# Opened PSUM sums for residual rows, a halved product and reordered powers at the end of an attention block

**Profiler page.** How to read it: one execution, slowest core, us unless ns; L and a number is a source line. 1 busy time by engine, 2 the same in 40 slices (tenths; PEclk the granted TensorE clock), 3 DMA queues, 4 the chain that set the end, 5 groups by cost and what they waited for, 6 DMA issues and landing times.

```text
span 155.2 us, 3246 instructions
## 1 busy us (share of the span) xinstructions
PE 145.1 (94%) x1091; PEld 132.1 (85%) x1091; DVE 121.4 (78%) x356; ACT 77.3 (50%) x206; POOL 85.6 (55%) x84
## 2 busy tenths in 40 slices
PE   7998898999999879999999999999999999999950
PEld 2797697999999638989999979999999999979830
DVE  0088989988965789999486567999999999895771
ACT  2224960215504989980412326677777777741030
POOL 3073799799999984006777600254544455560230
PEclk9999999999999999999999999999999999999995
DMA  4999999995970004502992149999899994104303
GB/s 158 286 396 412 295 214 270 209 124 102 184 127 2 0 0 101 106 0 33 340 347 90 54 120 320 405 361 346 293 326 309 319 314 162 38 34 136 121 0 118
DMA packets 19764, 29.37 MB, mean 189 GB/s; under 512 B 4854, under 2 KB 14198, under 8 KB 19748
## 3 DMA queue, kind: packets, MB, share of 16 engines
q1 hardware_dynamic: 16984, 21.69, 44.6%
q0 software_dynamic: 1840, 6.31, 17.5%
q10 hardware_dynamic: 924, 1.17, 2.5%
HBM read 19.94 MB, written 5.28 MB: 163 GB/s over the span
## 4 chain that ended last, share of the span: by engine, by line
PE 69%; DVE 13%; ACT 7%; POOL 7%; issue 2%; DVEq 0%; POOLq 0%
PE psum L760 17%; PE psum L788 13%; PE psum L802 12%; PE psum L910 4%; PE psum L578 4%; POOL wu_l L495 3%; PE psum L544 3%; PE psum L649 2%; DVE prod L355 2%; PE psum L775 2%; DVE es L1275 2%; DVE pv L364 1%; POOL rstd L444 1%; PE psum L843 1%; ACT x L977 1%
## 5 line engine op out<-in xcount | busy, mean ns | idle before, releaser
L529 POOL DMA_INDIRECT ys_rows<-yb,xid x22 | 21.1, 961 | 25.2 <-ACT yb L1175 25.2
L1165 ACT ACTIVATE wu<-psum,wring 128x128 f32<-128x128 f32 x92 | 26.0, 371 | 11.3 <-PE psum L788 11.3
L1462 DVE SCALAR_TENSOR_TENSOR tb<-psum,wring,wu 128x128 f32<-128x128 f32 x92 | 25.9, 344 | 0.8
L802 PE MATMUL psum<-wring,tb 128*128 128x128 f32 x184 | 24.6, 276 | 0.2 <-DVE tb L1462 0.2
L788 PE MATMUL psum<-xTb,wring 128*128 128x128 f32 x184 | 24.3, 275 | 0.1
L802 PEld LDWEIGHTS psum<-wring,tb 128*128 128x128 f32 x184 | 22.4, 192 | 1.1 <-DVE tb L1462 1.0
L788 PEld LDWEIGHTS psum<-xTb,wring 128*128 128x128 f32 x184 | 22.4, 192 | 0.3 <-issue 0.3
L519 POOL DMA_INDIRECT xs_rows<-xT_s,slot x14 | 13.8, 989 | 14.6 <-DVE slot L1395 10.6
L364 POOL TENSOR_TENSOR pv<-es,vt 128x896 f32<-128x896 f32 (+3 forms) x5 | 16.5, 3410 | 1.2 <-DVE es L1275 1.2
L760 PE MATMUL psum<-dsf_h,wu_h 128*128 128x384 f32 (+1 forms) x48 | 11.6, 352 | 0.0
L666 PE MATMUL psum<-ident_s,pv 128*128 128x128 f32 x98 | 11.3, 272 | 0.0
(11 more groups left out here) (186 smaller groups left out, 285.5 us busy)
## 6 DMA issues: line engine op xcount, KB each, us to landing
wring<-wexp SPq DMA_DIRECT2D x23, 514.0 KB, 4.8
wu<-raw POOLq DMA_DIRECT2D x2, 1536.0 KB, 11.7
raw<-wsh SPq DMA_DIRECT2D x2, 768.0 KB, 9.2
xs_rows<-zero_s SPq DMA_DIRECT2D x1, 1472.0 KB, 15.9
ys_rows<-zero_s SPq DMA_DIRECT2D x1, 896.0 KB, 17.6
xT_s<-xT SPq DMA_DIRECT2D x2, 384.0 KB, 5.5
wu<-wsh SPq DMA_DIRECT2D x1, 768.0 KB, 7.7
wu<-wu_h POOLq DMA_DIRECT2D x1, 768.0 KB, 5.7
```

The costliest lines, as they stand in the source:

```text
L529: pool.indirect_dma_start(ys_dram, bass.IndirectOffsetOnAxis(ap=xid[:, j:j + 1], axis=0), yb[:, j % NY, :], None)\
L802: ins = mm(y_ps(j), tb[:, j % NTT, c, :], wring[:, j % NR, W2 + c * P:W2 + (c + 1) * P], start=(c == 0), stop=(c == HC - 1))
L1165: ins = A(eb[:, j % NEB, c, :], ps[U_BANKS[j % NU]][:, c * P:(c + 1) * P], ACT.Exp, bias=wring[:, j % NR, B1 + c:B1 + c + 1])
L1462: ins = V.scalar_tensor_tensor(tb[:, j % NTT, c, :], ps[U_BANKS[j % NU]][:, c * P:(c + 1) * P], wring[:, j % NR, B1 + c:B1 + c + 1], eb[:, ...
```

**Timings so far.**

- time, median of 3 (lowest to highest): 157.82 us (157.49 to 158.56)
- profiled execution: own time, span: 157.07 us, 155.2 us
- granted TensorE clock, mean: 0.989
- TensorE matmul busy: 145.1 us, 94%
- VectorE busy: 121.4 us, 78%
- GpSimd busy: 85.6 us, 55%
- ScalarE busy: 77.3 us, 50%
- chain that ended last: TensorE 69%, VectorE 13%, ScalarE 7%, GpSimd 7%

**Task.**

```python
h = tok(x)                                 # (64, 14, 128) tokens, 896 rows in 7 tiles of 128
a = layernorm(h)
q, k, v = a @ Wq.T + bq, a @ Wk.T + bk, a @ Wv.T + bv      # each reshaped to (512, 14, 16)
attn = softmax(einsum('bqd,bkd->bqk', q, k) * 0.25)        # 512 small 14 x 14 matrices
out = einsum('bqk,bkd->bqd', attn, v).reshape(B, L, D) @ Wo.T + bo + a
h = h + layernorm(out) * gamma + beta
x3 = layernorm(h)                          # then: router convolution, shared convolution (9 taps),
h = h + ffn(x3)                            # top 2 of 10 experts, and a last layernorm
```

**Change tried.** Six PSUM banks' sums (three for the projection, "o", three for the second residual, "h") are opened by a bf16 product of ones, after which ScalarE writes the residual rows over the sum, and TensorE adds the bias and the products to them. Head 2's product is made in two halves, and four of its sixteen slices are transposed before head 1's scores go back. The reciprocals of heads 2 and 3 are written to PSUM. The second projection is issued after the first of head 3's three parts; `inv_std` calls stand earlier in GpSimd's order, two `outer_low` calls later; ScalarE's order is changed to match.

```diff
+ROW_ORDER = (("o", 1), ("o", 0), ("h", 0), ("h", 1), ("o", 2), ("h", 2))
...
+            inv_std(1, 0)
             pool.wait_ge(S("wu_h_done"), 2)
             outer_low(0, 0)
             outer_low(0, 1)
-            inv_std(1, 0)
+            inv_std(1, 1)
             outer_low(0, 2)
+            inv_std(1, 2)
             outer_low(1, 0)
-            inv_std(1, 1)
-            outer_low(1, 1)
-            inv_std(1, 2)
-            outer_low(1, 2)
             for k in range(len(GROUPS)):
                 inv_std(2, k)
+            for g in (1, 2):
+                outer_low(1, g)
...
+            def open_sums(kind, k):
+                bank, n = {"o": O_BANKS, "h": H2_BANKS}[kind][k], len(LN_GROUPS[k])
+                mm(ps[bank][:, 0:n * D], ones_b[:], ones_b[:].rearrange("p (o d) -> p o d", o=1).broadcast_to([P, n, P]), start=True, stop=False)\
+                    .then_inc(S("opened"), 1)
+            def bias_in(kind, k):
+                bank, n = {"o": O_BANKS, "h": H2_BANKS}[kind][k], len(LN_GROUPS[k])
+                pe.wait_ge(S("rows_in"), ROW_ORDER.index((kind, k)) + 1)
+                bias_row({"o": 3, "h": 4}[kind], ps[bank][:, 0:n * D], LN_GROUPS[k], False)
...
             score_columns(1, (0, DH), True)
+            pe.wait_ge(S("prod2"), 1)
+            score_columns(2, (0, 4), False)
             pe.wait_ge(S("q_done"), 1)
             scores_back(1)
-            pe.wait_ge(S("prod2"), 1)
-            score_columns(2, (0, DH), True)
+            score_columns(2, (4, DH // 2), False)
+            pe.wait_ge(S("prod2"), 2)
+            score_columns(2, QK_HALVES[1], True)
+            pe.wait_ge(S("k_done"), 3)
+            open_sums("o", 1)
...
-            pe.wait_ge(S("sub_done"), 3)
-            residual_and_bias(0)
-            pe.wait_ge(S("k_done"), 3)
-            residual_and_bias(1)
-            for part in range(2):
-                pe.wait_ge(S(f"pv1_{part}"), 1)
-                contexts((1, 2), PV_PARTS[1][part], part == 1)
+            pe.wait_ge(S("es_done"), 3)
+            open_sums("o", 0)
+            open_sums("h", 0)
+            bias_in("o", 1)
+            pe.wait_ge(S("pv1_0"), 1)
+            contexts((1, 2), PV_PARTS[1][0], False)
+            pe.wait_ge(S("pv1_1"), 1)
+            contexts((1, 2), PV_PARTS[1][1], True)
+            bias_in("o", 0)
             pe.wait_ge(S("pv2_0"), 1)
             contexts((3, 4), PV_PARTS[2][0], False)
             attention_out(0)
+            pe.wait_ge(S("es_done"), 4)
+            open_sums("h", 1)
             pe.wait_ge(S("pv2_1"), 1)
             contexts((3, 4), PV_PARTS[2][1], True)
-            for part in (0, 1):
-                pe.wait_ge(S(f"pv3_{part}"), 1)
-                contexts((5, 6), PV_PARTS[3][part], False)
+            pe.wait_ge(S("pv3_0"), 1)
+            contexts((5, 6), PV_PARTS[3][0], False)
+            attention_out(1)
+            open_sums("o", 2)
+            pe.wait_ge(S("pv3_1"), 1)
+            contexts((5, 6), PV_PARTS[3][1], False)
+            open_sums("h", 2)
             pe.wait_ge(S("pv3_2"), 1)
             contexts((5, 6), PV_PARTS[3][2], True)
-            attention_out(1)
-            residual_and_bias(2)
+            bias_in("o", 2)
+            for k in range(len(LN_GROUPS)):
+                bias_in("h", k)
             attention_out(2)
-            for bank, tiles in zip(H2_BANKS, LN_GROUPS):
-                residual(bank, h, tiles)
-                bias_row(4, ps[bank][:, 0:len(tiles) * D], tiles, False)
+            for tiles in LN_GROUPS:
...
+            def rows_in(kind, k):
+                act.wait_ge(S("opened"), ROW_ORDER.index((kind, k)) + 1)
+                bank, src = {"o": (O_BANKS[k], x1), "h": (H2_BANKS[k], h)}[kind]
+                sl = slice(LN_GROUPS[k][0], LN_GROUPS[k][-1] + 1)
+                A(tiles3(ps[bank], len(LN_GROUPS[k])), src[:, sl, :], ACT.Copy).then_inc(S("rows_in"), 1)
...
             score_rows(2)
+            rows_in("o", 1)
             exps(2)
             score_rows(3)
             act.wait_ge(S("ld_outer"), 32)
             A(wu_h[:, 0], raw02[:, 0], ACT.Copy).then_inc(S("wu_h_done"), 1)
+            rows_in("o", 0)
+            rows_in("h", 0)
             exps(3)
             A(wu_h[:, 3], raw02[:, 1], ACT.Copy).then_inc(S("wu_h_done"), 1)
+            context_rows(0)
             act.wait_ge(S("ld_rc"), 32)
             A(wrc1_h[:], wrc1_s[:], ACT.Copy).then_inc(S("rch_done"), 1)
-            context_rows(0)
+            rows_in("h", 1)
             context_rows(1)
...
             diagonals(0)
+            rows_in("o", 2)
+            rows_in("h", 2)
             context_rows(2)
             diagonals(1)
-            act.wait_ge(S("wu_sum"), 32)
-            A(wu_h[:, 1], wu12[:, 0], ACT.Copy).then_inc(S("wu_h_done"), 1)
-            diagonals(2)
...
-            act.wait_ge(S("wu_l_pool"), 3)
-            for a in (0, T + 2):
-                A(xp[:, a:a + 2], ...).then_inc(S("xp_zero"), 1)
+            act.wait_ge(S("wu_sum"), 32)
+            A(wu_h[:, 1], wu12[:, 0], ACT.Copy).then_inc(S("wu_h_done"), 1)
+            diagonals(2)
             A(wu_h[:, 2], wu12[:, 1], ACT.Copy, scale=-1.0).then_inc(S("wu_h_done"), 1)
...
                 link(V.tensor_reduce(sden[:, h, :], weight(h), AX.X, ALU.add))
-                link(V.reciprocal(sden[:, h, :], sden[:, h, :]))
-                V.tensor_tensor(weight(h), weight(h), sden[:, h, :].rearrange("p (r o) -> p r o", o=1).broadcast_to([P, T, T]),
+                inverse = ps[S_BANK[h]][:, SS + 4:SS + 4 + T] if h >= 2 else sden[:, h, :]
+                link(V.reciprocal(inverse, sden[:, h, :]))
+                V.tensor_tensor(weight(h), weight(h), inverse.rearrange("p (r o) -> p r o", o=1).broadcast_to([P, T, T]),
                                 ALU.mult).then_inc(S("es_done"), 1)
...
-            product_qk(V, 2).then_inc(S("prod2"), 1)
+            for half in QK_HALVES:
+                product_qk(V, 2, *half).then_inc(S("prod2"), 1)
...
             for k in (1, 2):
                 dve.wait_ge(S("o_mm"), k + 1)
                 ln_stats(1, o_ps, k)
-            for k in (1, 2):
                 scaled_less_mean(k)
```

More of the change, by code:

```diff
@@ L673, in residual @@
                 mm(ps[bank][:, 0:len(tiles) * D], ident_s[:], src[:, tiles[0]:tiles[-1] + 1, :], start=True, stop=False)
-            def residual_and_bias(k):
-                residual(O_BANKS[k], x1, LN_GROUPS[k])
-                bias_row(3, ps[O_BANKS[k]][:, 0:len(LN_GROUPS[k]) * D], LN_GROUPS[k], False)
             def attention_out(k):
@@ L1073, in _ @@
             A(both[:, NT, :], zero_s[:, 0:E], ACT.Copy).then_inc(S("zeroed"), 1)
-            act.wait_ge(S("wu_l_pool"), 3)
-            for a in (0, T + 2):
-                A(xp[:, a:a + 2], zero_s[:].rearrange("p (t b) -> p t b", b=B), ACT.Copy).then_inc(S("xp_zero"), 1)
+            act.wait_ge(S("wu_sum"), 32)
+            A(wu_h[:, 1], wu12[:, 0], ACT.Copy).then_inc(S("wu_h_done"), 1)
+            diagonals(2)
             A(wu_h[:, 2], wu12[:, 1], ACT.Copy, scale=-1.0).then_inc(S("wu_h_done"), 1)
@@ L1083, in _ @@
                 A(by_tile(xh[:])[:, tile_range(2, k)], tile_columns(k), ACT.Copy).then_inc(S("xh_done"), 1)
+            act.wait_ge(S("wu_l_pool"), 3)
+            for a in (0, T + 2):
+                A(xp[:, a:a + 2], zero_s[:].rearrange("p (t b) -> p t b", b=B), ACT.Copy).then_inc(S("xp_zero"), 1)
             for k in range(len(LN_GROUPS)):
```

**Estimate beforehand.** The kernel was taken as a relay between engines, waits running through VectorE's softmax, then GpSimd, until 40.6 us. 157.8 less 1.8 is 156.0; with 0.1 off the gain, 156.1 us, range 155.0 to 157.5.

**Outcome.** Change in run time: +0.63%.

| | before | after |
|---|---|---|
| time, median of 20 runs (lowest to highest) | 157.61 us (156.26 to 158.56) | 158.26 us (157.44 to 159.69) |
| ratio to before, 95% interval | | 1.0063 [1.0035, 1.009] |
| profiled execution: own time, span | 157.07 us, 155.2 us | 158.57 us, 156.8 us |
| granted TensorE clock, mean | 0.989 | 0.977 |
| chain that ended last | TensorE 69%, VectorE 13%, ScalarE 7%, GpSimd 7% | TensorE 69%, DMA 9%, VectorE 7%, GpSimd 6% |

The change made the kernel 0.6% slower; 156.1 us had been forecast. The kernel before is slower on the two other chips that the experiments used (medians 158.81 and 158.41 us), so experiments are compared by their ratio to the kernel before on the same chip.

A forecast was written before the change was run, and what follows sets the result against it.

The forecast's parts named there:

- The two 1.07 us multiplications: VectorE, early part: with a PSUM reciprocal they take 0.36 us, as head 1's did, saving 1.4 us on VectorE.
- Head 1's softmax: VectorE, early part: starts some 0.4 us later, since eight transposes take 0.9 us where about 0.5 was idle.
- GpSimd's last product: GpSimd, early part: products run back to back, take nearly nothing of VectorE's saving; the last still ends near 42.5 us.
- GpSimd's three powers for the second layernorm: GpSimd, middle part: the first comes about 1.9 us sooner, the second and third about 1.9 and 1.7 sooner.
- the third layernorm's rows: ScalarE, middle part: their start, behind both long roundings of weights, moves from 54.60 to 52.8 us.
- the 2.49 us of the forecast: GpSimd, middle part: length of the two low parts that the first power no longer waits behind.
- The convolution and the experts behind it run on TensorE and should shift whole: TensorE, after the middle part: the whole stretch moves sooner, 157.8 less 1.8 giving 156.0 us.
- the later low parts: GpSimd: they now stand before the middle weights' transfer, taking 0.1 us off the gain.
- The strongest rival: About 2 us new TensorE idle, delayed softmax and late middle weights cost TensorE's clock or the scatter's start: 158.6 us.

**Why the prediction was wrong.**

The main cause: VectorE's first difference for the shared convolution was held up by a GpSimd subtraction, 3.93 us instead of 1.48 before and about 1.15 undisturbed, on the path that sets the end. The change moved two low parts of the weights (2.5 us on GpSimd) from ahead of the third layernorm's powers to behind them, and so ahead of GpSimd's 3.5 us subtraction of the middle weights. The first difference keeps its distance from the last of these powers (it started 2.95 us after that power's end before the change and 3.02 after it), while the subtraction started at once before and 2.4 us later now. So the subtraction, which ended 0.47 us after the first difference began, now ended 2.9 us after it. Cutting that subtraction to 32 columns made the three differences take 3.36 us instead of 6.13 and brought the ratio to the old kernel to 0.9865 [0.9831, 0.9899], while the same cut in the old kernel gained nothing (1.0037 [1.0009, 1.0064]). The changed kernel itself measured 1.0063 [1.0035, 1.009], and 1.0032 [1.0001, 1.0062] on another chip.

Step by step. "Sooner" and "later" are differences of times counted from the start of GpSimd's first product for head 1 (30.90 us before, 30.77 after), since the executions are shifted against each other:

- The two 1.07 us multiplications were expected at 0.36 us with their reciprocals in PSUM. Right: both took 0.36, and VectorE's last weighted-value product ended 1.4 us sooner.
- Head 1's softmax was expected 0.4 us later for the four slices put ahead. It came 0.13 later, counted from the first transpose (4.76 us against 4.63), so less of the eight transposes showed than was reckoned.
- GpSimd's last product was expected to end where it had, near 42.5 us. It ended at 43.1, 0.8 us later: GpSimd waited 1.11 us for an accumulating transfer that took 13.46 us. In the old kernel's profile there was no such wait, but the old kernel, with only the subtraction cut, had one of 1.49 us in a profile on another chip. With a product moved ahead of the wait, the changed kernel's ratio was 0.993 [0.9901, 0.9958].
- GpSimd's three powers for the second layernorm were expected 1.9, 1.9 and 1.7 us sooner, and the third layernorm's rows 1.8. They came 1.1, 1.1 and 0.6 sooner, the rows 1.2. That goes with the transfer's wait: in the profile without it the first power came 2.6 us sooner, the third 2.0, the rows 2.4 and the first difference 1.9. The mechanism held for the first two; the wait was missing from the sum. (The two low parts ahead of the first power took 2.51 us; the 2.49 us of the forecast is the pair behind it.) The third had a further term: its statistics came 0.4 us later than before, behind a second wait of VectorE for TensorE (1.88 us).
- "The convolution and the experts behind it run on TensorE and should shift whole", less 0.1 us for the later low parts. This is the step that failed. Between the third layernorm's first rows, 1.2 us sooner, and the run of 72 shared products, 1.7 us later, 2.8 us were lost where 0.1 had been put. About 0.7 of them went before the differences: these need all three groups' rows, and the last group came only 0.6 us sooner. The rest is the collision: the first difference started 0.5 us sooner and the three ended 1.9 us later, ScalarE waited 1.7 us for them and TensorE 1.2 us for ScalarE. The rows that warned were in the trace of before: the subtraction from 55.60 to 59.06 and the differences from 58.59 on, nearly edge to edge. The low parts were moved in between, and only their effect on the transfer behind them was priced.
- The strongest rival, 158.6 us by a lower TensorE clock or a late scatter after new idle time, was near in its time by luck and not by its causes. The clock did fall to 0.50 behind 1.17 us of idle time on TensorE, but in a profile with six fill products there the clock stayed at 1.00, and the ratio was 1.0039 [1.0003, 1.0074], between the two measured without them. In the changed kernel's profile on the other chip the clock stayed at 1.00 as well, and TensorE waited 1.0 us for VectorE instead. VectorE, not TensorE, set the pace there.

The mechanism is the one that the reciprocals avoid. In these traces a VectorE instruction with both inputs in SBUF that started while GpSimd worked on SBUF ended a set time after GpSimd's instruction did. The old kernel's head 2 multiplication ended 0.21 us after GpSimd's product (35.34 and 35.13 us), head 3's 0.22 after (40.56 and 40.34), and on the other chip 0.22 after (42.28 and 42.06), though these took 1.06, 1.06 and 2.58 us. The first difference, which is larger, ended 1.0 us after the subtraction both before and after the change (60.07 and 59.06, 61.89 and 60.89). The Trainium skill, SBUF — State Buffer, states in its section "Who interferes with whom" that a VectorE instruction with two SBUF inputs contends with a GpSimd instruction that reads SBUF, and in its summary of rules for kernel authors that the later of the two is blocked until the first ends. By that rule, the traces agree: 3.93 us for the difference, and 0.36 us once one input of the multiplication was in PSUM.

Two single repairs brought about the same. With GpSimd's old order and the rest of the change kept, the ratio was 0.9933 [0.9877, 0.9989] by four executions; with the new order and one product ahead of the transfer's wait it was 0.993, with the collision still there. The two together, or the new order with only the low parts put back, were not run.

**What to carry to other kernels.**

Work that is moved "off the path" on GpSimd lands beside something: list what VectorE runs with two SBUF inputs at the new place, and price it at what is left of GpSimd's instruction, not at its own length. Work that gains time upstream may also meet the next collision sooner, as both sides of it need not move alike. And a wait that a single profile doesn't show may be there on the next chip: an accumulating transfer in front of a full engine deserves a product's slack, which here was worth about 1%.

**What the runs showed of the hardware that was not expected.**

- The hold-up lasts as long as GpSimd's instruction does: a 128x960 difference of 1.15 us took 3.93 beside a 3.5 us subtraction that began 0.6 us ahead of it, in all four executions profiled with the new order and the whole subtraction (3.92 to 3.93).
- The same accumulating transfer of weights (1.5 MB) took 13.32 to 14.10 us by the chain of waits in five executions; in the profile of before it took at most 12.2 us and was not waited for.
- 1.17 us of idle TensorE was followed by a fall of the granted clock in one execution (1.00 to 0.50, back at 68 us) and not in another of the same kernel on another chip (1.00 from 60 to 72 us).
